# A message-passing kernel: products read from PSUM, one-hots on ScalarE, counts moved, tile index innermost

**Profiler page.** One profiled execution on the slowest core, in us unless ns is written; L12 is line 12 of the kernel. 1 busy time (PEld: TensorE's weight loads), 2 busy tenths in 40 slices (PEclk: granted clock), 3 DMA queues, 4 the chain that ended last, 5 costly groups with the idle time before them and its releaser, 6 DMA issues.

```text
span 3642.7 us, 77785 instructions
## 1 busy us (share of the span) xinstructions
PE 2856.3 (78%) x21301; PEld 1950.8 (54%) x21301; DVE 3344.0 (92%) x5965; ACT 2555.5 (70%) x3957; POOL 2780.6 (76%) x2359
## 2 busy tenths in 40 slices
PE   5777777777688878888778888878877888878787
PEld 3445555454455555555555555555555555555554
DVE  6998899999799999999989999999998999999998
ACT  4666565666477777777767777777776777777776
POOL 5778878777377777777767777777776777777775
PEclk8999998999798898889989888998888988998998
DMA  7443333333222222222112222222212222222221
GB/s 135 118 115 113 113 116 114 116 115 116 61 52 49 51 51 49 50 53 49 49 46 49 49 51 51 49 49 52 51 41 55 49 49 50 53 49 49 52 51 30
DMA packets 234480, 242.82 MB, mean 67 GB/s; under 512 B 70072, under 2 KB 156794, under 8 KB 234324
## 3 DMA queue, kind: packets, MB, share of 16 engines
q1 hardware_dynamic: 158404, 186.59, 17.5%
q0 software_dynamic: 75488, 54.16, 8.3%
q10 hardware_dynamic: 560, 1.81, 0.2%
HBM read 200.22 MB, written 42.10 MB: 67 GB/s over the span
## 4 chain that ended last, share of the span: by engine, by line
POOL 64%; issue 21%; DVE 9%; DMA 3%; PE 2%; DVEq 1%; SPq 0%; ACT 0%; ACTq 0%
POOL xg L306 55%; POOL yg L306 8%; DMA yg<-y_table,idx_dst 2%; DVE spread L496 2%; DVE prod L449 1%; PE acc L902 1%; DVE msg L468 1%; DMA hi_all<-hi_rows 1%; DVE cols_new L384 1%; DVE onehot L486 1%; DVE prod L438 0%; DVE x_masked L394 0%; DVE rest L475 0%; DVE prod L610 0%; DVE src_pairs L536 0%
## 5 line engine op out<-in xcount | busy, mean ns | idle before, releaser
L306 POOL DMA_INDIRECT xg<-node_table,idx_src x1764 | 2059.3, 1167 | 629.3 <-issue 536.7
L902 PE MATMUL acc<-onehot,spread 128*128 128x392 bf16 x9408 | 1777.6, 350 | 214.2 <-DVE spread L496 214.2
L902 PEld LDWEIGHTS acc<-onehot,spread 128*128 128x128 bf16 x9408 | 955.7, 104 | 923.9 <-DVE spread L496 231.0
L701 ACT ACTIVATE dist<-iota,neg_hi 128x392 bf16<-128x392 f16 x1960 | 1042.6, 609 | 10.4 <-issue 10.4
L306 POOL DMA_INDIRECT yg<-y_table,idx_dst x588 | 719.3, 1223 | 204.9 <-issue 166.4
L468 DVE TENSOR_REDUCE msg<-prod 128x128 f32<-128x2048 f32 (+1 forms) x392 | 787.3, 2008 | 0.0
L847 PE MATMUL w_ps<-w_now,ea 112*128 112x256 bf16 x2352 | 382.4, 292 | 491.0 <-ACT prod L729 490.9
L708 ACT ACTIVATE onehot<-dist 128x1960 bf16<-128x1960 bf16 x392 | 719.4, 1835 | 37.8 <-PE acc L902 4.7
L438 DVE TENSOR_TENSOR prod<-prod,xg 128x1024 f32<-128x1024 f32 x588 | 693.4, 1219 | 2.4 <-DMA xg<-node_table,idx_src 2.4
L729 ACT ACTIVATE prod<-w_ps 128x1024 f32<-128x1024 f32 x588 | 590.9, 1005 | 7.0 <-PE w_ps L847 6.9
L496 DVE TENSOR_TENSOR spread<-dst_pairs,parts 128x1024 bf16<-128x1024 bf16 x882 | 577.5, 683 | 0.0
(11 more groups left out here) (126 smaller groups left out, 1518.2 us busy)
## 6 DMA issues: line engine op xcount, KB each, us to landing
cols_now<-one_hot_columns SPq DMA_DIRECT2D x294, 196.0 KB
ea<-edge_parts SPq DMA_DIRECT2D x294, 192.0 KB, 2.4
xg<-node_table,idx_src POOLq DMA_INDIRECT x1764
one_hot_columns<-cols_new SPq DMA_DIRECT2D x50, 392.0 KB
hi_all<-hi_rows SPq DMA_DIRECT2D x50, 196.0 KB
yg<-y_table,idx_dst POOLq DMA_INDIRECT x588
edge_parts<-yh SPq DMA_DIRECT2D x147, 64.0 KB
lo_all<-lo_rows SPq DMA_DIRECT2D x100, 64.0 KB
```

What stands on the lines that cost most here:

```text
L306: pool.indirect_dma_start(out=to[:, b, t * width:(t + 1) * width], out_offset=None, in_=rows, in_offset=bass.IndirectOffsetOnAxis(ap=idx[w ...
L701: ins = nc.scalar.activation(dist[:, t - first, :], iota[:], ACT.Abs, bias=neg_hi[:, bass.ds(local * G + t, 1)])
L902: last = nc.tensor.matmul(acc[:, 0:HI], spread[:, b, n, t * P:(t + 1) * P], onehot[:, b, t, :], start=False, stop=end and k == 2 and t == ...
```

**Old kernel.**

| what | us |
|---|---|
| time, median of 3 (3644.41 to 3648.46) | 3645.97 |
| profiled execution, its own time | 3644.84 |
| span of that execution | 3642.7 |
| VectorE (DVE) busy | 3344.0 (92%) |
| TensorE (PE) matmul busy | 2856.3 (78%) |
| GpSimd (POOL) busy | 2780.6 (76%) |
| ScalarE (ACT) busy | 2555.5 (70%) |
| chain that ended last | POOL 64%, issue 21%, DVE 9%, DMA 3%, PE 2% |

**Task.**

```python
x_j = node_features[col]
m = jnp.einsum('ei,ej,ijh->eh', x_j, edge_attr_e3nn, W_msg_tp) * norm_msg_tp
m = jax.nn.silu(m)
m = m @ W_msg_lin * norm_lin
agg = jax.ops.segment_sum(m, row, num_segments=n_nodes)
...
def _nnconv(x, src, dst, edge_attr, Wn, bn, Wr, b, n_nodes):
    w = jax.nn.relu(edge_attr @ Wn + bn).reshape(E, f_in, f_out)
    msg = jnp.einsum('ei,eio->eo', x[src], w)
    sums = jax.ops.segment_sum(msg, dst, num_segments=n_nodes)
    cnt = jax.ops.segment_sum(jnp.ones((E,), dtype=x.dtype), dst, num_segments=n_nodes)
    aggr = sums / jnp.maximum(cnt, 1.0)[:, None]
    return aggr + x @ Wr + b
```

**Modification.**

- The products of a layer read the weights from PSUM, with the ReLU in the same instruction (a maximum with 0, then the product); ScalarE's evacuation is gone. There are four instructions of 512 elements a group in place of two of 1024. The weights' matmuls wait for the products of the group before.
- In the layers ScalarE makes all eight one-hot tiles; in the first pass VectorE makes two and ScalarE six.
- The counts leave the first pass; in the first layer eight more matmuls a group add the destination masks into a PSUM bank, and one matmul at its end turns them into counts by node.
- Masks, message parts and spread have the tile index innermost; one mask of each kind is made for a group in place of two pair masks and a plain one. The mask that the spread reads is copied to a PSUM bank first, and ScalarE copies the first pass's edge features to PSUM.
- The low part of the message is made one group later; the layer loop is written out three times for VectorE and TensorE.

```diff
-FIRST_ACT_TILE = (3, 3)
+FIRST_ACT_TILE = 2
...
-        src_mask = sb("src_mask", [P, TILES * LO], bf16)
-        src_pairs = sb("src_pairs", [P, 2, G * LO * 2], bf16)
-        dst_pairs = sb("dst_pairs", [P, TILES * LO * 2], bf16)
-        row_f = sb("row_f", [P, TILES, 2], f16)
-        col_f = sb("col_f", [P, TILES, 2], f16)
+        masks = sb("masks", [P, GROUPS * 2 * LO * G], bf16)
...
+        ea0_ps = (q0, cnt)
+        mask_words = q1[:].bitcast(i32)
+        mask_ps = q1[:].bitcast(bf16)[:, 0:2 * LO * G].rearrange("p (b c) -> p b c", b=2)
...
+            first_view = [prod[:, b, 0:G * ROW_Y].rearrange("p (o t j) -> p o t j", o=F, t=G) for b in range(2)]
+
             def products(g, u, b, h):
                 dve.wait_ge(gathered[b][h], gathers_done(u, b, h))
                 if h == 1:
                     dve.wait_ge(S["picked"], upto(g - GROUPS, 1, 1))
-                dve.wait_ge(S["evac_done"], upto(g - GROUPS, 2, h + 1))
-                view = prod[:, b, h * HALF * FF:(h + 1) * HALF * FF].rearrange("p (t o i) -> p t o i", o=F, i=F)
-                nc.vector.tensor_tensor(
-                    view, view, xg[:, b, h * HALF * F:(h + 1) * HALF * F].rearrange("p (t i) -> p t i", i=F)
-                    .unsqueeze(2).broadcast_to([P, HALF, F, F]), ALU.mult).then_inc(S["prod_done"], 1)
+                dve.wait_ge(S["w_done"], upto(g - GROUPS, 2, h + 1))
+                for k in range(2):
+                    t = h * HALF + k * 2
+                    ins = nc.vector.scalar_tensor_tensor(
+                        out=prod[:, b, :].rearrange("p (o x) -> p o x", o=F)[:, :, t * F:(t + 2) * F],
+                        in0=w_ps[h][:, k * 512:(k + 1) * 512].rearrange("p (o x) -> p o x", o=F), scalar=0.0,
+                        in1=xg[:, b, t * F:(t + 2) * F].unsqueeze(1).broadcast_to([P, F, 2 * F]),
+                        op0=ALU.max, op1=ALU.mult)
+                ins.then_inc(S["prod_done"], 1)
             def first_products(g, u, b):
-                dve.wait_ge(ea0_in[b], u * 16 + 16)
-                dve.wait_ge(S["red_done"], upto(g, 1, 1) - 1)
-
-                def multiply(rows, first, last):
+                dve.wait_ge(S["ea0_copied"], g + 1)
+
+                def multiply(rows, at, first, last):
                     w = last - first
                     return nc.vector.tensor_tensor(
-                        prod[:, b, first * ROW_Y:last * ROW_Y].rearrange("p (t o j) -> p t o j", o=F, j=F_EDGE0),
+                        first_view[b][:, :, first:last, :].rearrange("p o t j -> p t o j"),
                         rows.rearrange("p (t o j) -> p t o j", o=F, j=F_EDGE0),
-                        ea0_now[:, b, first * F_EDGE0:last * F_EDGE0].rearrange("p (t j) -> p t j", j=F_EDGE0)
+                        at[:, first * F_EDGE0:last * F_EDGE0].rearrange("p (t j) -> p t j", j=F_EDGE0)
                         .unsqueeze(2).broadcast_to([P, w, F, F_EDGE0]), ALU.mult)
                 for h in range(2):
                     dve.wait_ge(gathered[b][h], gathers_done(u, b, h))
                     end = min((h + 1) * HALF, FETCH_FROM[b])
-                    ins = multiply(yg[:, b, h * HALF * ROW_Y:end * ROW_Y], h * HALF, end)
+                    ins = multiply(yg[:, b, h * HALF * ROW_Y:end * ROW_Y], ea0_ps[b][:], h * HALF, end)
                     if h == 1:
                         dve.wait_ge(S["y_row_mm"], upto(g, 1, 1))
-                        ins = multiply(w_ps[1][:, b * 512:b * 512 + N_FETCH[b] * ROW_Y], end, G)
+                        ins = multiply(w_ps[1][:, b * 512:b * 512 + N_FETCH[b] * ROW_Y], ea0_now[:, b, :], end, G)
                     ins.then_inc(S["prod_done"], 1)
+                place_mask(g, g, b, 0)
...
             def split_message(g, b, source, ready, count):
                 dve.wait_ge(ready, count)
-                dve.wait_ge(S["mid_part"], g + 1)
                 nc.vector.tensor_tensor(rest[:, b, :], source[:, b, :], top_half(source[:, b, :]), ALU.subtract
                                         ).then_inc(S["rest_done"], 1)
+
+            def low_part(g, b):
+
                 dve.wait_ge(S["rest_done"], g + 3)
-                dve.wait_ge(S["s_ready"], upto(g, 3, 0) - 3)
                 nc.vector.tensor_tensor(parts[:, b, 2, :], rest[:, b, :], top_half(rest[:, b, :]), ALU.subtract
                                         ).then_inc(S["low_done"], 1)
@@ -487,24 +485,30 @@
                                                   None, ALU.is_equal)
                 ins.then_inc(S["oh_dve"], 1)
-            def spread_part(g, b, n, pairs):
-
+            def place_mask(g, local, b, k):
+                dve.wait_ge(S["masks_made"], GROUPS if k else g + 1)
+                nc.vector.tensor_scalar(mask_words[:, b * LO * G // 2:(b + 1) * LO * G // 2], mask_of(k, local).bitcast(i32), 0, None,
+                                        ALU.bitwise_or).then_inc(S["mask_placed"], 1)
+
+            def spread_part(g, b, n):
+
+                dve.wait_ge(S["mask_placed"], g + 1)
                 ready, count = ((S["hi_part"], g + 3), (S["mid_part"], g + 3), (S["low_done"], g + 1))[n]
                 dve.wait_ge(ready, count)
                 dve.wait_ge(S["scat_done"], upto(g, 1, 0) - 1)
-                shape = [P, G, LO, F // 2, 2]
+                shape = [P, LO, F, G]
                 nc.vector.tensor_tensor(
-                    spread[:, b, n, :].rearrange("p (t a o two) -> p t a o two", a=LO, o=F // 2, two=2),
-                    pairs.rearrange("p (t a two) -> p t a two", a=LO, two=2).unsqueeze(3).broadcast_to(shape),
-                    parts[:, b, n, :].rearrange("p (t o two) -> p t o two", o=F // 2, two=2).unsqueeze(2).broadcast_to(shape),
+                    spread[:, b, n, :].rearrange("p (a o t) -> p a o t", a=LO, o=F),
+                    mask_ps[:, b, :].rearrange("p (a t) -> p a t", a=LO).unsqueeze(2).broadcast_to(shape),
+                    parts[:, b, n, :].rearrange("p (o t) -> p o t", o=F).unsqueeze(1).broadcast_to(shape),
                     ALU.mult).then_inc(S["s_ready"], 1)
-            def spread_first(g, b):
-                for n in (0, 2, 1):
-                    spread_part(g, b, n, src_pairs[:, b, :])
-
-            def dst_pairs_of(local):
-                return dst_pairs[:, bass.ds(local * (G * LO * 2), G * LO * 2)]
+            def mask_of(k, local):
+                return masks[:, bass.ds(local * (2 * LO * G) + k * LO * G, LO * G)]
+
+            def spread_group(g, b):
+                for n in range(3):
+                    spread_part(g, b, n)
...
+                shape = [P, 2, LO, G]
+                nc.vector.tensor_tensor(
+                    masks[:, bass.ds(g * (2 * LO * G), 2 * LO * G)].rearrange("p (n a t) -> p n a t", n=2, a=LO),
+                    lo_f[:, :, bass.ds(g * G, G)].unsqueeze(2).broadcast_to(shape),
+                    iota[:, 0:LO].unsqueeze(1).unsqueeze(3).broadcast_to(shape), ALU.is_equal).then_inc(S["masks_made"], 1)
                 mask_x(g + 1, u + b, 1 - b)
+                if behind:
+                    split_message(g - 1, 1 - b, act_msg, S["silu_done"], g + 2)
                 if b == 0:
                     make_columns(u + 1)
                     dve.wait_ge(S["y_high"], u + 1)
                     nc.vector.tensor_tensor(ys[:], ys[:], yh[:], ALU.subtract).then_inc(S["y_sub1"], 1)
                 first_products(g, u, b)
                 if behind:
-                    split_message(g - 1, 1 - b, act_msg, S["silu_done"], g + 2)
-                one_hots(g, g, b, range(FIRST_ACT_TILE[0]))
-                dve.wait_ge(S["cnt_mm"], g + 1)
-                for o, f, w in ((crow, row_f, QUARTER), (ccol, col_f, 32)):
-                    shape = [P, G, w // 2, 2]
-                    ins = nc.vector.tensor_tensor(
-                        o[:].rearrange("p (t w two) -> p t w two", w=w // 2, two=2),
-                        f[:, bass.ds(g * G, G), :].unsqueeze(2).broadcast_to(shape),
-                        iota[:, 0:w].rearrange("p (w two) -> p w two", two=2).unsqueeze(1).broadcast_to(shape), ALU.is_equal)
-                ins.then_inc(S["cnt_oh"], 1)
+                    low_part(g - 1, 1 - b)
+                one_hots(g, g, b, range(FIRST_ACT_TILE))
                 if behind:
-                    dve.wait_ge(S["masks_made"], g + 1)
-                    spread_first(g - 1, 1 - b)
+                    dve.wait_ge(S["masks_made"], g)
+                    spread_group(g - 1, 1 - b)
...
             def layer_group(g, u, local, b, behind=True):
                 pick(g, local, b)
                 if behind:
-                    spread_part(g - 1, 1 - b, 0, dst_pairs_of(local - 1))
+                    low_part(g - 1, 1 - b)
+                    spread_part(g - 1, 1 - b, 0)
                 sum_picks(g, b)
                 if behind:
-                    spread_part(g - 1, 1 - b, 2, dst_pairs_of(local - 1))
-                    spread_part(g - 1, 1 - b, 1, dst_pairs_of(local - 1))
```

(168 more changed lines are left out.)

21 lines of the change are left out of this document (1 added, 20 removed).

**Forecast.** The prediction took GpSimd's issue of gathers as the bound, VectorE close behind. 3646 us less 105 us (layers two and three) and 110 us (first pass) gave about 3430 us, range 3310 to 3540 us.

**Effect.** Run time went up by 0.6%.

The changed kernel takes 3667.66 us (median of 4 runs, 3663.67 to 3674.37) where the kernel before takes 3646.57 us (median of 4, one run more than in the table above): a ratio of 1.006, 95% interval 1.0042 to 1.0077. It is slower by 0.6%. The profiled span is 3663.4 us against 3642.7 us, so the traces differ by 20.7 us.

What follows compares the result with a forecast made beforehand.

Steps and rivals of the forecast that it cites:

- The first pass: In the first pass, GpSimd should set about 8.0 us a group, where it took 9.15 us: 110 us less.
- The layers, two and three: In layers two and three, VectorE decides at 8.3 us a group: 105 us less for the two.
- Layer one: In layer one, eight count matmuls add 1.5 us a group to a busy TensorE, so no gain was given.
- The way to the other side: Layer spreads slow from 0.65 to about 1.1 us: some 410 us more, near 3840 us; any slowdown over 0.2%: chance 0.12.

**Why the prediction was wrong.**

**The main cause.** The kernel is 0.6% slower because the change puts a wait for a load at the head of ScalarE's order in the first pass. ScalarE copies the next group's edge features to PSUM as the first instruction of a group, and most of VectorE's products read them there; for every second group their load is issued behind six stores and more, and ScalarE idles 8 us for it, 392 us in all. With that copy moved to the end of ScalarE's group, and nothing else, the kernel took 3352.83 us, 8.1% less than before and 314.8 us less than as changed. With the copy left in place and that load issued ahead of the stores, it took 3401.49 us. With the copy alone added to the kernel before, it took 3930.07 us in its one run, 283 us more than before.

**The first pass: the step that failed.** The prediction said that GpSimd would set about 8.0 us a group there, 110 us less in all. It lasted 10.99 us a group, 180 us more, set by ScalarE's wait. The sum weighed how long each engine works and not in which order one engine waits: ScalarE's new copy, and the load that it waits for, stood in it at nothing. In the kernel before, only VectorE's products need the features: one such load is issued at 602.21 us, the products that read it start 7.00 us later, at 609.21 us, and no wait of VectorE in the first pass is put down to these loads. The change gives them a reader that stands earlier (the copy runs at 612.58 us, 2.94 us after its load was issued), and puts behind it the copy of the middle part, the one-hots and the silu. These lie in a loop: the silu feeds the next split on VectorE, that order ends with the last split of the edge parts, and SyncE issues stores and load only behind it. So most of each 8 us (315.6 / 49 = 6.4 us) is added to a round of two groups, 22 us. With the wait out of the way the estimate itself was near: 7.77 us a group with the copy at the end, GpSimd's gathers of 982 ns back to back with 0.3 us between them. That kernel, at 3352.83 us, is 77 us below the 3430 us predicted, mainly because layer one gained what the prediction had put at nothing.

**The layers, two and three: right.** The prediction took 8.3 us a group, set by VectorE, and 105 us less for the two. Between 2050 and 2700 us a group takes 8.35 us (78 `picks`, started from 2051.9 to 2694.6 us), with VectorE busy 621.8 of 650 us, and the two layers lost 99.1 us. Before, GpSimd never paused but for its 0.3 us and a gather took 1174 ns; now a gather takes 944 ns and GpSimd waits for VectorE. With the spread's mask read from SBUF again, and nothing else changed but the mask's copy gone, a gather took 1013 ns and the two layers 26.5 us more. No run put the products back to SBUF or the one-hots back to VectorE, so how the rest of the 99.1 us divides between them is open. The Trainium skill, page "SBUF — State Buffer", section "Who interferes with whom", says that a VectorE instruction with two SBUF inputs contends with a GpSimd instruction that reads SBUF, and one with at most one SBUF input, outside the two-port performance modes, does not. The traces agree in direction (1174 ns, 1013 ns with the mask alone in SBUF, 944 ns with products and mask in PSUM, and 0.94 us for an undisturbed gather before); that the gather's own reading of SBUF is what VectorE holds up, no run shows.

**Layer one: mis-sized.** The prediction gave this layer no gain, because of the eight added matmuls a group. It took 57.5 us less. Between 1250 and 1900 us a group takes 8.18 us (79 `picks`, started from 1256.7 to 1894.5 us), less than in layer two, although TensorE is busy 632.27 of 650 us there. VectorE still set the pace: no wait of VectorE in that stretch is put down to TensorE, while TensorE waited 13.5 us for VectorE's products. The added matmuls took the 1.5 us a group that they were priced at (118.5 us in 79 groups), and TensorE had room for them at a granted clock of 1.00, its level of 2.4 GHz.

**The way to the other side.** The prediction's strongest way to a slower kernel was a spread that loses its two elements a cycle with a mask in PSUM and takes about 1.1 us. It did not happen: 684 ns for 1024 elements after, 683 ns before, where a product of 1024 4-byte elements from SBUF took 1220 ns. The Trainium skill, page "Vector Engine (DVE) Microarchitecture Reference", section "5.1 Performance modes — why throughput varies by op and dtype", states that the one-port mode of two results a cycle asks for inputs and outputs of 2 bytes that lie next to each other. The trace agrees, with one of the two inputs in PSUM. The kernel did get slower, by another road that the prediction did not see.

**What to carry to other kernels.**

When a change gives a loaded buffer a new reader, look for the new reader's place in its engine's order and for the load's place in its queue: the copy here costs 0.2 us, and its wait cost over 300 us. A sum of busy times cannot show this; a stage in which no engine is over 70% busy can. Where a change gains in one stage and loses in another, split the time by stage before judging it: here 157 us gained in the layers hid behind 180 us lost in the first pass.

**What was not expected of the hardware.**

Layer one, with eight more matmuls a group, is faster than layer two: 8.18 us a group against 8.35 us. The windows show a granted clock of 1.00 in layer one, where TensorE is busy 97% of the time, and 0.94 in layer two, where it is busy 84%. In the timeline the 24 matmuls that fetch rows, and VectorE's `picks` that need them, first in layer one:

```profile
1605.95 1.50 PE L852 MATMUL cnt<-tab_parts,cols_now 98*128 98x128 bf16 x24
...
1608.20 0.60 DVE L518 TENSOR_TENSOR picks<-cnt,masks 128x256 f32<-128x256 f32 x1
```

and soon after the start of layer two:

```profile
2004.98 1.04 PE L840 MATMUL w_ps<-w_now,ea 112*128 112x256 bf16 x4 [4.43 <-DVE prod L432]
...
2007.00 2.75 PE L852 MATMUL cnt<-tab_parts,cols_now 98*128 98x128 bf16 x24
...
2009.93 0.62 DVE L518 TENSOR_TENSOR picks<-cnt,masks 128x256 f32<-128x256 f32 x1 [1.08 <-PE cnt L852]
```

The same 24 matmuls take 2.75 us and not 1.50 us, and VectorE waits 1.08 us for them. The granted clock was 0.53 in the stretch of the 2.75 us, nearly the lower of its two levels (1.2 of 2.4 GHz), and 1.00 in that of the 1.50 us. It had fallen at 1996 us, after TensorE had waited 2.44 us for VectorE's products, and it stayed at 0.50 through the wait of 4.43 us. What this costs over 650 us stands in the lines of `picks`, first in layer one (1250 to 1900 us), then in layer two (2050 to 2700 us):

```profile
L518 DVE TENSOR_TENSOR picks<-cnt,masks 128x256 f32<-128x256 f32 x79 | 47.9, 607 | 13.2 <-issue 12.7
L518 DVE TENSOR_TENSOR picks<-cnt,masks 128x256 f32<-128x256 f32 x78 | 48.5, 622 | 24.7 <-issue 12.5 <-PE cnt L852 11.8
```

VectorE waited 11.8 us for these matmuls in layer two, 0.15 us a group, and none that the trace puts down to them in layer one: that is nearly the whole difference of 0.17 us a group. That the counts' matmuls keep the clock up in layer one, by keeping TensorE busy, was not tested: no run here took them away or added them to layer two.
